# Attention A of a transformer block: score products, maxima's products and masks of the first four heads in another order

### What is the reference?

```python
def _L0_attn_a_ref(x, Wq_sem, Wk_sem, Wq_geo, Wk_geo, Wv, Wo):
    q = jnp.concatenate([q_sem, q_geo], axis=-1)      # 16 heads of 16
    k = jnp.concatenate([k_sem, k_geo], axis=-1)
    scores = jnp.einsum('bhqd,bhkd->bhqk', q, k).astype(jnp.float32) * scale
    causal = jnp.tril(jnp.ones((S, S), dtype=bool))
    scores = jnp.where(causal, scores, jnp.finfo(jnp.float32).min)
    attn = jax.nn.softmax(scores, axis=-1).astype(v.dtype)
    out = jnp.einsum('bhqk,bhkd->bhqd', attn, v)
    out = out.transpose(0, 2, 1, 3).reshape(B, S, ATTN_DIM)
    return out @ Wo.T

x = x + _L0_attn_a_ref(_layernorm(x, axis=-1), ...)
x = x + _L0_ffn_ref(...)
x = x + _L0_attn_b_ref(...)
x = x + _L0_ffn_ref(...)
```

### What was edited?

For the first four heads, `scores2` no longer finishes one bank after the other. It issues the score products of all three banks (four products), then the four products with the maxima, then the three masks, each of which releases its bank's exponential. The products, their operands and the waits on `p2_exp` stay; the waits stand ahead of each bank's score product, as before. For the other twelve heads the order of the instructions is as before.

```diff
+                def mask(to, n):
+                    diagonals = to[:, 0:P] if n == 1 else to.rearrange("p (b c) -> p b c", c=P)[:, 0:4:3, :]
+                    pe.matmul(diagonals, mask_b[:, :], ident_b[:, :] if n == 1 else ident_b[:, :].rearrange(
+                        "p (o c) -> p o c", o=1).broadcast_to([P, 2, P]), start=False, stop=True,
+                              skip_group_check=True).then_inc(p2_mm, 1)
+
                 for j, (to, jts) in enumerate(P2_BANKS):
                     if u:
                         pe.wait_ge(p2_exp, 3 * u + j - 2)
@@ -1252,15 +1258,19 @@
                         w = S - jt * P
                         pe.matmul(to[:, c:c + w], ks[:, k, g, jt * P:(jt + 1) * P], qs[:, k, g, jt * P:S],
                                   start=(c == 0), stop=False, skip_group_check=True)
-                        if q < DIRECT:
+                        c += w
+                    if q >= DIRECT:
+                        mask(to, len(jts))
+                if q < DIRECT:
+                    for to, jts in P2_BANKS:
+                        to, c = bank[to], 0
+                        for jt in jts:
+                            w = S - jt * P
                             pe.matmul(to[:, c:c + w], msel[:, u % PIECE, :], mrow[:, q, jt * P:S],
                                       start=False, stop=False, skip_group_check=True)
-                        c += w
-                    n = len(jts)
-                    diagonals = to[:, 0:P] if n == 1 else to.rearrange("p (b c) -> p b c", c=P)[:, 0:4:3, :]
-                    pe.matmul(diagonals, mask_b[:, :], ident_b[:, :] if n == 1 else ident_b[:, :].rearrange(
-                        "p (o c) -> p o c", o=1).broadcast_to([P, 2, P]), start=False, stop=True,
-                              skip_group_check=True).then_inc(p2_mm, 1)
+                            c += w
+                    for to, jts in P2_BANKS:
+                        mask(bank[to], len(jts))
```

### What did one profiled run look like?

How to read it: one execution, slowest core, us unless ns; L and a number is a source line. 1 busy time by engine, 2 the same in 40 slices (tenths; PEclk the granted TensorE clock), 3 DMA queues, 4 the chain that set the end, 5 groups by cost and what they waited for, 6 DMA issues and landing times.

```text
span 291.6 us, 4847 instructions; the slowest of 8 cores (288.1 to 291.6 us)
## 1 busy us (share of the span) xinstructions
PE 263.5 (90%) x1661; PEld 219.3 (75%) x1661; DVE 207.9 (71%) x498; ACT 156.5 (54%) x315; POOL 143.0 (49%) x142
## 2 busy tenths in 40 slices
PE   8699899999977797799899997999969989898895
PEld 6478666576547585689799897898969979897684
DVE  7866885587665679855687968689596883947553
ACT  8752315565662243225776667366773837755242
POOL 9840099100000218771868488485876738271400
PEclk9979999999999999789799999899999979999999
DMA  6959997000007101330000403013040000000001
GB/s 169 281 188 124 118 117 79 4 3 3 2 2 221 67 2 26 141 122 2 1 0 2 162 2 126 1 35 129 0 129 0 2 1 0 2 0 0 2 1 36
DMA packets 7731, 16.82 MB, mean 58 GB/s; under 512 B 1276, under 2 KB 3804, under 8 KB 7708
## 3 DMA queue, kind: packets, MB, share of 16 engines
q1 hardware_dynamic: 6960, 15.42, 20.8%
q10 hardware_dynamic: 748, 1.10, 3.2%
HBM read 13.06 MB, written 0.26 MB: 46 GB/s over the span
## 4 chain that ended last, share of the span: by engine, by line
PE 46%; DVE 18%; issue 10%; POOL 10%; ACT 7%; DMA 5%; ACTq 1%; DVEq 0%; POOLq 0%; SPq 0%
PE psum L1145 8%; PE psum L1512 8%; PE psum L1362 4%; PE psum L1156 4%; DMA ffn_raw<-in_w 3%; PE psum L1228 3%; PE psum L1253 3%; PE psum L1538 3%; PE psum L1273 3%; ACT qs L514 2%; POOL ninv L471 2%; PE psum L1374 2%; POOL w_lo L428 2%; PE psum L1256 2%; DVE big_lo L924 2%
## 5 line engine op out<-in xcount | busy, mean ns | idle before, releaser
L664 ACT ACTIVATE relu<-psum,bias,scale 128x256 f32<-128x256 f32 x64 | 31.8, 568 | 6.4 <-PE psum L1499 4.8
L428 POOL TENSOR_TENSOR w_lo<-w_raw,w_hi 128x512 fp32r<-128x512 f32 (+1 forms) x24 | 29.3, 1233 | 11.8 <-DVE w_hi L905 11.8
L833 DVE CUSTOM_DVE_ANT_0 xn<-psum,maskrow 128x512 f32<-128x512 f32 (+1 forms) x64 | 27.3, 487 | 10.2 <-PE psum L1228 10.0
L595 ACT ACTIVATE U<-psum 128x512 f32<-128x512 f32 (+1 forms) x48 | 22.7, 531 | 18.3 <-PE psum L1261 18.3
L1512 PE MATMUL psum<-attn,vsb 128*128 128x256 f32 x128 | 32.0, 395 | 0.0
L968 DVE TENSOR_TENSOR attn<-relu 128x512 f32<-128x512 f32 x32 | 28.3, 888 | 3.7 <-ACT relu L664 3.6
L1512 PEld LDWEIGHTS psum<-attn,vsb 128*128 128x128 f32 x128 | 24.6, 202 | 3.0
L463 POOL TENSOR_TENSOR kvinv<-kvss,expo 128x8 f32<-128x8 f32 x8 | 13.1, 1637 | 25.3 <-DVE kvss L1014 25.3
L369 POOL TENSOR_TENSOR varied<-mv,eps 128x2 f32<-128x2 f32 (+1 forms) x8 | 1.6, 204 | 48.2 <-DVE mv L766 48.1
L1156 PE MATMUL psum<-woa_hi 128*128 128x512 f32 x79 | 22.8, 433 | 0.0
L478 POOL TENSOR_TENSOR g_lo<-gated,g_hi 128x256 fp32r<-128x256 f32 x16 | 12.3, 771 | 17.1 <-ACT g_hi L712 16.9
(11 more groups left out here) (215 smaller groups left out, 792.9 us busy)
## 6 DMA issues: line engine op xcount, KB each, us to landing
w_raw<-in_wb SPq DMA_DIRECT2D x8, 896.0 KB, 5.7
ffn_raw<-in_w SPq DMA_DIRECT2D x3, 768.0 KB, 9.7
qs<-U SPq DMA_DIRECT2D x12, 128.0 KB, 8.8
ks<-U ACTq DMA_DIRECT2D x8, 128.0 KB, 9.9
qw_raw<-in_wq SPq DMA_DIRECT2D x4, 256.0 KB, 6.0
U<-in_wqk SPq DMA_DIRECT2D x2, 384.0 KB, 6.9
xres<-in_x SPq DMA_DIRECT2D x2, 256.0 KB, 3.0
ks<-U SPq DMA_DIRECT2D x4, 128.0 KB, 11.7
```

Source lines behind the costliest of these rows:

```text
L428: pool.tensor_tensor(w_lo[p % 2][:, at], w_raw[p % 2][:, at], w_hi[p % 2][:, at].bitcast(F32), ALU.subtract).then_inc(w_lo_set, 1)
L595: act.activation(PT[:, k % 2, g, 512 * j:512 * j + n], bank[P2_BANKS[j][0]][:, 0:n], ACT.Exp, scale=float(DH) ** -0.5).then_inc(p2_exp, 1)
L664: act.activation(relu[hh][:, j, :], bank[SIM_BANKS[j // 2]][:, (j % 2) * OWN:(j % 2 + 1) * OWN], ACT.Relu, bias=bias[p % 2][:, j, hh:hh + ...
L833: last = dve.tensor_tensor_reduce(masked[:, (3 * n + j) % 2, c:c + w], bank[to][:, c:c + w], maskrow[:, S - w:S], 1.0, -3.0e38, ALU.add, A ...
```

### What were the times without the change?

| | before |
|---|---|
| median of 3 runs | 293.82 us (293.37 to 294.41) |
| profiled execution, its own time | 293.71 us |
| its span on the slowest core | 291.6 us |
| TensorE busy | 263.5 us (90%) |
| VectorE busy | 207.9 us (71%) |
| ScalarE busy | 156.5 us (54%) |
| TensorE's share of the chain that ended last | 46% |
| granted TensorE clock, 41 to 55 us | 1.00 |

### What did the forecast say?

TensorE bounds the 3.44 us steps; after the change a 2.9 us exponential loop would. Saving 0.5 us a step, 2.0 us in four heads, less 0.3 us for later DMA, gives 1.7 us: 292.1 us, range 291.0 to 293.5 us.

### Faster or slower?

The kernel now needs 1.0% less time.

| | before | after |
|---|---|---|
| median | 293.6 us (293.16 to 294.41, 4 runs) | 291.23 us (291.05 to 291.63, 4 runs) |
| ratio to before | | 0.990, 95% interval 0.9854 to 0.9947 |
| profiled execution, its own time | 293.71 us | 291.17 us |
| its span on the slowest core | 291.6 us | 289.0 us |

The kernel is faster: by 2.4 us from median to median, by 2.9 us (1.6 to 4.3) by the ratio. The quotient of the two medians is 0.992 and lies in the ratio's interval. The forecast was 1.7 us, the right way and too small.

A forecast was written before the change was run, and what follows sets the result against it.

The forecast's parts named there:

- TensorE bounds these steps and saves what it doesn't spend: First four heads' steps: TensorE runs without waiting on another engine, 3.44 us a step; the 1.7 us saved should last.
- The mechanism, changes of row count, eight to two: Transposed scores: changes between 128-row and 64-row products cost TensorE time; eight in a head become two.
- The cost of a change, put at 0.13 us and 0.7 us a head: Transposed scores: 1.0 us put to eight row-count changes, about 0.13 us each; two left, 0.7 us less per head.
- The exponentials, all late, hold every step at 2.9 us: Mask to next mask through the head before's third exponential: a 2.9 us loop, not TensorE's 2.75 us, sets the step.
- The DMA with the fifth head's maxima, later by the exponentials, takes 0.3 us back: Fifth and sixth heads' maxima go out behind the third head's exponentials, about 1 us later; 0.3 us taken off.
- The other side, a 64-row product that costs 0.43 us wherever it stands: Maxima's products: nothing saved, loop about 3.6 us; with later DMA about 1.0 us slower, 294.8 us; chance of slower 0.04.

### Why was the forecast right in kind and too small?

The main cause of the outcome: TensorE loses 0.13 to 0.20 us, in the mean 0.15 us, each time it goes from a product of 128 rows to one of 64 rows or back, eight times for each of the first four heads before and twice after. With the maxima's products widened to 128 rows by zeros and the old order kept, so that no such change was left, a head's transposed scores fell from 2.72 to 1.51 us and the kernel from 294.19 to 289.7 us, ratio 0.9852 (0.9761 to 0.9943). The new order reached 1.77 us a head, took 3.02 us out of the stage of the first four heads, from the first to the fifth head's transposed scores (14.21 to 11.19 us), and the kernel went to 0.990 of its time (0.9854 to 0.9947), 2.9 us.

- **TensorE bounds these steps and saves what it doesn't spend: right.** The stage shrank, and from its end on both traces have the same length within about 0.2 us in the median of the cores (26.26 and 26.39 us to the last head, 209.70 and 209.79 us from there to the end of the span). Nearly nothing later gave the time back.
- **The mechanism, changes of row count, eight to two: right.** It was inferred from one difference of two rows, and could have been the order itself. Widening the rows without touching the order settled it, and with six changes left (both score products of the second bank ahead of its two maxima's products) a head took 2.32 us, between 2.72 us with eight and 1.51 us with none.
- **The cost of a change, put at 0.13 us and 0.7 us a head: too small; this is the first step that failed.** A head saves 2.72 - 1.77 = 0.95 us. The forecast took a head without the maxima's products at 1.00 us and these four products at 0.72 us, the price of the plain scores, and left 1.0 us for the changes. Both prices were too high. Of the 1.00 us, 0.12 us belong to the value products behind that head, which start 0.16 us after its last mask where a plain product starts 0.04 us after it. With the row count kept, the four products interleaved with the scores cost 0.63 us (1.47 us from the first score product to the last mask against 0.84 us without them). So 1.21 us were spent on the changes.
- **The exponentials, all late, hold every step at 2.9 us: applied too widely; this is the larger miss.** The forecast set each step by this loop and took 0.5 us off each, so a larger saving on TensorE alone would not have moved it. The steps, from one head's start to the next one's, took 2.94, 2.58, 2.81 and 2.87 us, against 3.88, 3.43, 3.48 and 3.43 us before: 0.94, 0.85, 0.67 and 0.56 us less. The first had no such wait, as the transposes of the maxima stand behind its masks, 0.35 us in which the exponentials catch up. The second lost 0.09 us, the third 0.27 us and the fourth 0.38 us, 0.74 us together of the 3.8 us that TensorE saves in four heads. Only two turns of the loop were as long as forecast, 2.83 and 2.84 us from the second head's masks to the third's and on to the fourth's: the first head has no turn ahead of it, and the fifth has no maxima's products in its own. Their length was right with luck: the loop was said to run through the third bank's exponential and one score product behind it, but it ran through the second bank's, 0.27 us less, and three score products, 0.60 us instead of 0.3 us. The first step of before is also the longest, mostly for the same transposes, and I had put all four at 3.44 us.
- **The DMA with the fifth head's maxima, later by the exponentials, takes 0.3 us back: no time of its own is seen.** It is issued 0.8 us later against TensorE's work, but the fifth head's start is delayed by 0.09 us only, as much as the third's, which waits for no DMA; with the masks alone at the end the delay is the same 0.09 us, though there the fifth head starts 2.9 us after the DMA's issue and in the changed kernel 2.1 us after it. With the masks put ahead of the maxima's products, so that each bank's last maxima's product releases its exponential, the waits inside the heads were gone and the stage took 10.58 us: that is 0.61 us of what the late exponentials cost. The DMA does become the limit with 128 rows: there three of the eight cores wait for it, and their stage is 0.5 to 1.0 us longer than the others'.
- **The other side, a 64-row product that costs 0.43 us wherever it stands: wrong.** Four in a row took 0.84 us, 0.21 us each. By its own terms, with four products at 0.43 us, that loop would also have added up to about 3.75 us, not 3.6 us.

With the masks alone moved to the end and all eight changes kept, the kernel was slower, 295.44 us, ratio 1.0037 (1.0008 to 1.0067). So the change under study gains by fewer changes of row count, and the late masks take something back.

The Trainium skill, "TensorEngine Tiling (Array Packing)", section Key Properties, has the rule that a change of the tiling mode drains TensorE. The traces agree as far as they show it: the weights of a 64-row product behind a 128-row one are loaded only when their own product starts, those of a 128-row one 0.24 us ahead. The size, 0.15 us a change in the mean, is from these runs.

### What carries over to other kernels?

Count how often TensorE's stream changes the number of rows, and multiply by 0.15 us (as measured here) before anything else: a short operand padded with zeros to the row count of its neighbours cost no columns, and the kernel that had it had the shortest stage of all that were tried (9.51 us in the median of the cores; the whole times don't part it from the kernel with the masks ahead of the maxima's products). Where rows can't be matched, group the products by row count, but release the readers as early as the grouping allows: here the masks at the very end cost 0.6 us of the 3.6 us that the same grouping could give. When a penalty is read as the rest of a difference, price the useful work with a row of the same arrangement, up to the same kind of product behind it, since what it is overpriced by is taken from the penalty. And a wait that the profile puts down to a DMA is checked against a place without one: here the same wait stood there.

### What did the runs show of the hardware that was not expected?

- A 64-row product is not cheaper in a mixed stream but dearer: the same 16 products with twice the rows made the stage 4.7 us shorter, with no change of order.
- Interleaving kinds of products is free while the row count stays: score product, maxima's product and bf16 mask in turn, each adding onto columns just written; the two of 512 columns started 0.24 us apart, as score products do.
- A bf16 mask product between two wide products added 0.04 us; three of them in a row took 0.20 us, 0.07 us each. Ahead of the value products, whose weights have 32 columns, a mask took 0.16 us.
- The first product behind a change is followed later than the others of its kind: of the four maxima's products in a row in after, the first (512 columns) takes 0.34 us to the next one's start, where a score product of 512 columns takes 0.23 us.
